# A state-space layer's complex products: two engines and two pieces, or one engine and four pieces

**Profiler page.** How to read it: one execution, slowest core, us unless ns; L and a number is a source line. 1 busy time by engine, 2 the same in 40 slices (tenths; PEclk the granted TensorE clock), 3 DMA queues, 4 the chain that set the end, 5 groups by cost and what they waited for, 6 DMA issues and landing times. The chain is left out here.

```text
span 1742.3 us, 37855 instructions
## 1 busy us (share of the span) xinstructions
PE 1312.9 (75%) x13364; PEld 1132.0 (65%) x13365; DVE 1058.1 (61%) x3271; ACT 642.2 (37%) x1547; POOL 586.3 (34%) x628
## 2 busy tenths in 40 slices
PE   0348688699999994679765166999974689999980
PEld 0348566588789993558654144777754579999980
DVE  8992444577143441843599744777729866666655
ACT  0010233242234442225677244666601434444430
POOL 5470000133357762307200110211103047777760
PEclk9999999599999997789988677999965799999995
DMA  1000000400167875641266585555206047778747
GB/s 53 1 1 2 19 1 0 179 2 1 53 200 255 260 246 130 173 121 28 83 275 262 219 263 155 163 159 169 80 10 244 0 157 259 256 258 258 236 132 242
DMA packets 129117, 244.01 MB, mean 140 GB/s; under 512 B 24374, under 2 KB 97950, under 8 KB 126680
## 3 DMA queue, kind: packets, MB, share of 16 engines
q1 hardware_dynamic: 113248, 211.82, 37.4%
q0 software_dynamic: 15360, 29.54, 4.7%
q10 hardware_dynamic: 376, 0.88, 0.2%
HBM read 184.50 MB, written 70.11 MB: 146 GB/s over the span
## 5 line engine op out<-in xcount | busy, mean ns | idle before, releaser
L1424 POOL DMA_INDIRECT ex_xg<-moe_rows,moe_idcols x160 | 171.9, 1075 | 99.1 <-ACT ex_y L1519 64.0
L1894 PE MATMUL bi_ps<-positions,bi_spread 64*32 64x128 f32 x4128 | 139.8, 290 | 65.0 <-ACT bi_spread L1904 50.1
L1430 POOL DMA_INDIRECT moe_picked<-ex_y,moe_tocols x160 | 162.6, 1016 | 61.4 <-issue 46.6
L1894 PEld LDWEIGHTS bi_ps<-positions,bi_spread 64*32 64x32 f32 x4128 | 119.9, 115 | 85.1 <-ACT bi_spread L1904 60.2
L1459 PE MATMUL ex_pg<-ex_xT,ex_w 128*128 128x128 f32 x1280 | 169.1, 275 | 0.0
L1459 PE MATMUL ex_pl<-ex_xT,ex_w 128*128 128x128 f32 x1280 | 169.1, 275 | 0.0
L1471 PE MATMUL ex_py<-moe_wd,ex_mid 128*128 x640 | 164.9, 380 | 1.2 <-DVE ex_mid L1570 0.7
L1459 PEld LDWEIGHTS ex_pl<-ex_xT,ex_w 128*128 128x128 f32 x1280 | 155.8, 192 | 0.0
L1459 PEld LDWEIGHTS ex_pg<-ex_xT,ex_w 128*128 128x128 f32 x1280 | 155.7, 192 | 0.1
L2349 ACT ACTIVATE a_pr<-a_sc,a_nm 128x257 f32<-128x257 f32 x256 | 115.5, 500 | 108.4 <-DVE a_nm L2294 108.2
L412 PE MATMUL s_ps<-s_x,s_q 64*64 64x32 f32 x1024 | 66.4, 311 | 105.1 <-DVEq L360 103.7
(11 more groups left out here) (444 smaller groups left out, 2664.8 us busy)
## 6 DMA issues: line engine op xcount, KB each, us to landing
ex_w<-in_m_w SPq DMA_DIRECT2D x160, 515.0 KB
a_bt<-attn_bias SPq DMA_DIRECT2D x64, 516.0 KB, 5.9
attn_bias<-bi_T SPq DMA_DIRECT2D x14, 2322.0 KB
out_yg<-moe_picked SPq DMA_DIRECT2D x32, 256.0 KB, 4.7
pj_yg<-moe_picked SPq DMA_DIRECT2D x24, 240.0 KB, 6.3
moe_wd<-in_m_down SPq DMA_DIRECT2D x1, 3840.0 KB
ex_xg<-moe_rows,moe_idcols POOLq DMA_INDIRECT x160
moe_picked<-ex_y,moe_tocols POOLq DMA_INDIRECT x160, 3.9
```

What stands on the lines that cost most here:

```text
L1424: nc.gpsimd.indirect_dma_start(xg[t % R][:], None, m.table, bass.IndirectOffsetOnAxis(idcols[:, t:t + 1], 0), bounds_check=m.NTOK - 1, oob ...
L1430: nc.gpsimd.indirect_dma_start(m.picked, bass.IndirectOffsetOnAxis(tocols[:, t:t + 1], 0), y[t % RY][:], None, bounds_check=m.K * m.NTOK - ...
L1894: last = nc.tensor.matmul(ps[s % 4][g * MB:(g + 1) * MB, i // 3, (i % 3) * NBK:(i % 3 + 1) * NBK], spread[s % 2][rw, c, i], pos[rw, table, ...
```

**Timings so far.**

| what | value |
|---|---|
| time, median of 3 runs | 1747.37 us |
| the profiled execution's time | 1744.12 us |
| its span in the profile | 1742.3 us |
| busy: PE, DVE, ACT, POOL | 75%, 61%, 37%, 34% |
| mean granted TensorE clock | 0.897 |
| 0 to 60 us: PE, DVE, POOL busy | 0, 51.26, 37.82 us |
| 60 to 200 us: PE, DVE, POOL busy | 81.07, 94.05, 37.93 us |

**Task.**

```python
dt = jnp.exp(log_dt)                              # H = 256
A = -jnp.exp(inv_A_real) + 1j * A_imag            # (H, N), N = 64 states
dtA = A * dt[:, None]
dA = (1.0 + dtA / 2) / (1.0 - dtA / 2)
C_term = C * B[None]                              # C is the input x: (8, H, N), complex
V = jnp.exp(jnp.log(dA)[:, :, None] * jnp.arange(256))
K = 2.0 * jnp.einsum('chn,hnl->chl', C_term, V).real
```

**Modification.** Z becomes 4, so that a piece has 32 columns. The parameters (the fraction dA and its powers of two) are prepared once for all 128 columns before the pieces, with 2B and -2B as a new tile `b2`. GpSimd's block in this stage is removed with its semaphores; the DVE multiplies both planes in one operation by the real and by the imaginary factor, and then adds and subtracts the cross terms. The first part of `x` is formed in the same way. The number of matmuls stays the same.

```diff
-    Z = 2
+    Z = 4
     HZ = HH // Z
...
+        b2 = sb("b2", [P, 2, HH])
         qt = sb("qt", [P, 2, NB // 2, HZ])
...
+            dt, er, a, b, am, bb, den, nr, rr, ii = (tmp[:, n] for n in range(10))
+            V.scalar_tensor_tensor(a, er, -0.5, dt, ALU.mult, ALU.mult)
...
+            V.tensor_scalar(b2[:, 0], prm[:, 3], 2.0, None, ALU.mult)
+            own(V.tensor_scalar(b2[:, 1], prm[:, 4], -2.0, None, ALU.mult))
+            dve.wait_ge(c_ld, 16)
+
             def operands(z):
                 zs = slice(z * HZ, (z + 1) * HZ)
-                dt, er, a, b, am, bb, den, nr, rr, ii = (tmp[:, n, zs] for n in range(10))
-                V.scalar_tensor_tensor(a, er, -0.5, dt, ALU.mult, ALU.mult)
...
                 for k in range(1, levels):
                     n = 1 << k
-                    if k > 1:
-                        dve.wait_ge(qim, z * (levels - 1) + k - 1)
-                    pr = pw[:, k, 0, zs].unsqueeze(1).to_broadcast([P, n, HZ])
-                    pi = pw[:, k, 1, zs].unsqueeze(1).to_broadcast([P, n, HZ])
-                    V.tensor_tensor(q[:, 0, n:2 * n, zs], q[:, 0, 0:n, zs], pr, ALU.mult)
-                    own(V.tensor_tensor(qt[:, 0, 0:n], q[:, 1, 0:n, zs], pi, ALU.mult))
-                    V.tensor_tensor(q[:, 0, n:2 * n, zs], q[:, 0, n:2 * n, zs], qt[:, 0, 0:n], ALU.subtract).then_inc(qre, 1)
-                    dve.wait_ge(qre, z * (levels - 1) + k)
...
+                    low, high = q[:, :, 0:n, zs], q[:, :, n:2 * n, zs]
+                    pr, pi = (pw[:, k, c, zs].unsqueeze(1).unsqueeze(1).to_broadcast([P, 2, n, HZ]) for c in range(2))
+                    V.tensor_tensor(high, low, pr, ALU.mult)
+                    own(V.tensor_tensor(qt[:, :, 0:n], low, pi, ALU.mult))
+                    V.tensor_tensor(high[:, 0], high[:, 0], qt[:, 1, 0:n], ALU.subtract)
+                    own(V.tensor_tensor(high[:, 1], high[:, 1], qt[:, 0, 0:n], ALU.add))
+
+                t = xt[:, :, :, zs]
+                cr, ci = (cin[:, c, :, zs].unsqueeze(1).to_broadcast([P, 2, B, HZ]) for c in range(2))
+                bz = b2[:, :, zs].unsqueeze(2).to_broadcast([P, 2, B, HZ])
+                sr, si = (pw[:, 6, c, zs].unsqueeze(1).unsqueeze(1).to_broadcast([P, 2, B, HZ]) for c in range(2))
+                for a_ in range(NA):
+                    xa = x[:, :, a_, :, zs]
+                    if a_ == 0:
+                        V.tensor_tensor(xa, cr, bz, ALU.mult)
+                        own(V.tensor_tensor(t, ci, bz, ALU.mult))
+                    else:
+                        V.tensor_tensor(xa, x[:, :, a_ - 1, :, zs], sr, ALU.mult)
+                        own(V.tensor_tensor(t, x[:, :, a_ - 1, :, zs], si, ALU.mult))
+                    V.tensor_tensor(xa[:, 0], xa[:, 0], t[:, 1], ALU.add)
+                    own(V.tensor_tensor(xa[:, 1], xa[:, 1], t[:, 0], ALU.subtract))
                 dve.sem_inc(xdone, 1)
...
-        @block.gpsimd
-        def _(pool):
-            G = nc.gpsimd
...
-                    G.tensor_tensor(q[:, 1, n:2 * n, zs], q[:, 0, 0:n, zs], pi, ALU.mult)
-                    own(G.tensor_tensor(qt[:, 1, 0:n], q[:, 1, 0:n, zs], pr, ALU.mult))
-                    G.tensor_tensor(q[:, 1, n:2 * n, zs], q[:, 1, n:2 * n, zs], qt[:, 1, 0:n], ALU.add).then_inc(qim, 1)
...
                     pe.wait_ge(xdone, z + 1)
-                    pe.wait_ge(qre, (z + 1) * (levels - 1))
-                    pe.wait_ge(qim, (z + 1) * (levels - 1))
```

More of the change, by code:

```diff
@@ L227, in s4_phase @@
         pt = [ph.ps(f"pt{n}") for n in range(4)]
[L228 to L231, removed]
+        ld, c_ld, cl, ex, own_v = (sem(n) for n in ("params_in", "c_in", "cls_in", "exps", "own_v"))
+        xdone, kdone, kcopied_v, kcopied_s, hdone = (sem(n) for n in ("xdone", "kdone", "kcopied_v", "kcopied_s", "hdone"))
         tdone, tcopied, edge = sem("tdone"), sem("tcopied"), sem("edge")
@@ L297, in _ @@
             dve.wait_ge(ex, 1)
+            dt, er, a, b, am, bb, den, nr, rr, ii = (tmp[:, n] for n in range(10))
+            V.scalar_tensor_tensor(a, er, -0.5, dt, ALU.mult, ALU.mult)
+            own(V.scalar_tensor_tensor(b, prm[:, 2], 0.5, dt, ALU.mult, ALU.mult))
+            V.tensor_scalar(am, a, -1.0, 1.0, ALU.mult, ALU.add)
+            V.tensor_tensor(bb, b, b, ALU.mult)
+            own(V.tensor_tensor(nr, a, a, ALU.mult))
+            V.tensor_tensor(den, am, am, ALU.mult)
+            own(V.tensor_tensor(nr, nr, bb, ALU.add))
@@ new lines, in _ @@
+            V.tensor_tensor(den, den, bb, ALU.add)
+            own(V.tensor_scalar(nr, nr, -1.0, 1.0, ALU.mult, ALU.add))
+            own(V.reciprocal(den, den))
+            V.tensor_tensor(pw[:, 0, 0], nr, den, ALU.mult)
+            own(V.scalar_tensor_tensor(pw[:, 0, 1], b, 2.0, den, ALU.mult, ALU.mult))
+            for k in range(6):
+                r, i = pw[:, k, 0], pw[:, k, 1]
+                V.tensor_tensor(rr, r, r, ALU.mult)
+                V.scalar_tensor_tensor(pw[:, k + 1, 1], r, 2.0, i, ALU.mult, ALU.mult)
+                own(V.tensor_tensor(ii, i, i, ALU.mult))
+                own(V.tensor_tensor(pw[:, k + 1, 0], rr, ii, ALU.subtract))
@@ L299, in operands @@
+            V.tensor_copy(q[:, 0, 1], pw[:, 0, 0])
+            V.tensor_copy(q[:, 1, 1], pw[:, 0, 1])
+            V.tensor_scalar(b2[:, 0], prm[:, 3], 2.0, None, ALU.mult)
+            own(V.tensor_scalar(b2[:, 1], prm[:, 4], -2.0, None, ALU.mult))
+            dve.wait_ge(c_ld, 16)
             def operands(z):
                 zs = slice(z * HZ, (z + 1) * HZ)
-                dt, er, a, b, am, bb, den, nr, rr, ii = (tmp[:, n, zs] for n in range(10))
-                V.scalar_tensor_tensor(a, er, -0.5, dt, ALU.mult, ALU.mult)
@@ L303, in operands @@
[L303 to L320, removed]
@@ L321, in operands @@
-                V.tensor_copy(q[:, 0, 1, zs], pw[:, 0, 0, zs])
-                own(V.tensor_copy(q[:, 1, 1, zs], pw[:, 0, 1, zs]))
-                dve.sem_inc(pwr, 1)
                 for k in range(1, levels):
                     n = 1 << k
-                    if k > 1:
-                        dve.wait_ge(qim, z * (levels - 1) + k - 1)
-                    pr = pw[:, k, 0, zs].unsqueeze(1).to_broadcast([P, n, HZ])
-                    pi = pw[:, k, 1, zs].unsqueeze(1).to_broadcast([P, n, HZ])
-                    V.tensor_tensor(q[:, 0, n:2 * n, zs], q[:, 0, 0:n, zs], pr, ALU.mult)
-                    own(V.tensor_tensor(qt[:, 0, 0:n], q[:, 1, 0:n, zs], pi, ALU.mult))
-                    V.tensor_tensor(q[:, 0, n:2 * n, zs], q[:, 0, n:2 * n, zs], qt[:, 0, 0:n], ALU.subtract).then_inc(qre, 1)
-                    dve.wait_ge(qre, z * (levels - 1) + k)
@@ L377, in _ @@
                         "p (t d) -> p t d", t=2)).then_inc(hdone, 1)
-        @block.gpsimd
-        def _(pool):
-            G = nc.gpsimd
[L382 to L391, removed]
-                    G.tensor_tensor(q[:, 1, n:2 * n, zs], q[:, 0, 0:n, zs], pi, ALU.mult)
-                    own(G.tensor_tensor(qt[:, 1, 0:n], q[:, 1, 0:n, zs], pr, ALU.mult))
-                    G.tensor_tensor(q[:, 1, n:2 * n, zs], q[:, 1, n:2 * n, zs], qt[:, 1, 0:n], ALU.add).then_inc(qim, 1)
-                    pool.wait_ge(qim, z * (levels - 1) + k)
         @block.tensor
```

**Effect.** The edit saved 2.6% of the run time.

The changed kernel took 1701.89 us, the median of 4 runs (1699.75 to 1703.66), beside 1747.55 us for the kernel before: a ratio of 0.9738, with a 95% interval of 0.9722 to 0.9755. It is faster by 45.7 us; the forecast was 36 us, and its range began at 1702 us, 0.1 us above what was measured. The profiled execution after took 1702.83 us, with a span of 1701.0 us.

The account below looks back on a forecast made before the run. The DVE chain was taken to set the state-space stage's time, with TensorE waiting for operands. Operands 20 us earlier plus a tail 17 us shorter made 37 us, giving 1711 us, between 1702 and 1722.

Parts of the forecast that it names:

- two rates: State-space products: 1.04 ns per element on DVE alone, 3.2 ns beside GpSimd, so GpSimd's half costs more than it saves.
- the one fast product of 2048 elements: State-space products before the change: 2048 elements in 2.29 us, read as GpSimd not working beside the DVE, against 6.62 us.
- The DVE's time without GpSimd: One piece after: q 12.4 us, x 6.4 us, 36 operations' added cost 4.7 us; 23.5 us, four times 94 us.
- The fear that the joint four-dimensional forms run at the slow rate: Rival in q: joint broadcasts at 3.2 ns per element without GpSimd, about 103 us more, ending near 1813 us; slower 0.03.
- The preparation: Parameters prepared once for all pieces: 40 operations of 128 columns, about 13 us, after a start at 9.5 us.
- The tail with four pieces: Last operands to first output transpose: a quarter of the matmuls left, 23 us instead of 39.84, 17 us less.
- the sum: State-space stage: last operands 20 us earlier plus 17 us less behind them, 37 us in all.
- simply move forward: Stages behind the state-space stage: earlier by 37 us, give or take a few for granted clock and load timing.

**Why the prediction was right in its direction and wrong in its size.**

**The main cause of the gain: on q, GpSimd and the DVE took turns, so GpSimd's half lengthened the DVE's chain instead of shortening it.** The forecast read two rates from the trace, 1.04 ns per element for the DVE alone and 3.2 ns beside GpSimd, and concluded that GpSimd's half costs more than it saves. That step was right. In the kernel before, a DVE product of 2048 elements that met GpSimd took 6.58 us, and some 4.4 us of it passed before GpSimd's operation had ended. With GpSimd's half put back into the changed kernel, and nothing else, the last operands came 22.2 us later and the kernel took 1727.3 us, beside 1701.9 and 1705.4 us for the changed kernel in its two timings. These 22 us are the largest single part of the 39.7 us by which the layer became shorter. Without GpSimd but with two pieces, as before, the layer ended at 157.4 us in place of 188.8: 31.4 us of the 39.7 are there without the four pieces (5.0 us of them by preparing the parameters once), and the four pieces bring the other 8.3.

**How they collide was left open by the forecast; the runs show turns of whole operations.** The forecast took the one fast product of 2048 elements (2.29 us) for a stretch in which GpSimd does not work. In the trace of the kernel before, GpSimd's product was under way in it: the DVE's ran from 37.63 to 39.92 us, GpSimd's started at 37.74 and lasted 6.54 us. It was GpSimd that stood still there: it ended 4.36 us after the DVE's. With 24 independent GpSimd operations of 512 elements beside it, 24 operations of the DVE grew by 0.94 to 1.10 us each, from 0.22 to 1.27 us at 64 elements and from 2.29 to 3.3 us at 2048. A rate of 3.2 ns per element is thus not a rate at all; it is 1.04 ns of the DVE and 2.13 ns (4.36 us for 2048) of GpSimd, one after the other, and it holds only where both operations have the same size. The Trainium skill, "SBUF — State Buffer", section "Who interferes with whom", states that a DVE instruction with two SBUF inputs contends with a GpSimd instruction that reads SBUF, and that the port pair the two share is an exclusive lock; the trace agrees, with the ends that alternate at 2.14 and 4.36 us.

**The DVE's time without GpSimd: right.** The forecast put a piece at 23.5 us and four at 94 us; the trace has 94.4 us, from 20.86 to 115.30. The fear that the joint four-dimensional forms run at the slow rate, which would have ended near 1813 us, didn't come true: 2.29 us for 2048 elements.

**The preparation was sized too high.** Forecast: 13 us from a start at 9.5 us. Measured: 10.7 us from 10.18 us; operations that don't wait for one another overlap a little (two of them start at 10.85 and 11.05 us, and each takes 0.28 us). The last operands came at 115.30 us in place of the forecast 116.5.

**The tail with four pieces: right.** Forecast: 23 us from the last operands to the first output transpose in place of 39.84; measured: 22.65 us, and 23.06 us in another execution of the same kernel. By itself the split is worth less than this, since smaller pieces cost the DVE 9.6 us of fixed time; with two pieces in the changed kernel the layer ended 8.3 us later and the kernel took 1713.8 us.

**The step that failed: the size of the sum, and that the whole time would follow it to within 9 us.** The forecast added 20 us by which the last operands come sooner and 17 us of shorter tail, and let the later stages "simply move forward" by this sum, 37 us. That gave 1711 us, with 9 to 11 us of room to either side. The layer itself ended 39.7 us earlier: the operands came 21.4 us sooner, the tail was 17.2 us shorter, and between the first transpose and the next stage, where the forecast let nothing change, another 1.1 us went. In another execution of the changed kernel the layer ended 38.5 us earlier. So the sum was 1.5 to 2.7 us too small; the preparation of the parameters alone ended 1.6 us sooner than forecast. The larger part of the miss, 6.0 of the measured 45.7 us, is not in the layer, and there the forecast let nothing change.

That the 6 us come from an earlier start of the later stages was tested and is not borne out: the layer shifted back by 40.7 us cost 40.6 us, and the changed kernel timed again was 40.2 us faster than before, not 45.7. The likeliest reading is scatter between timings, but that is argued and not shown: the interval of the first gain reaches from 42.8 to 48.6 us and leaves the layer's 39.7 out, that of the second from 37.2 to 44.3 us and holds it. In 28 further runs the kernel before took between 1739.2 and 1753.2 us, where the three runs known to the forecast lay within 2 us; the stages behind the layer took from 1549.9 to 1557.4 us in eight profiles. The second timing of the changed kernel, 1705.4 us, lies inside the forecast's range and the first, 1701.9 us, 0.1 us below it, so on which side of that end the time fell was chance. A gain of 40 us is the better statement of what the change does, and 9 us of room below the forecast was too little for one timing of four runs.

**What stays open.** The preparation once in place of twice (5.0 us less in the trace) and the joint form of x (2.2 us more with its smaller pieces) weren't run by themselves. What makes the later stages differ by some us between executions, and so where the 6 us of the first timing come from, wasn't followed.

**What to carry to other kernels.**

Before you give GpSimd half of an elementwise job, look whether the DVE's operations of the same shape become longer while GpSimd runs; if the ends of the two engines alternate, they take turns, and every product moved back to the DVE saves the difference of the two engines' own times (here 2.1 ns against 1.04 ns per element). A DVE operation that meets GpSimd pays one GpSimd operation, so short DVE operations beside long GpSimd ones suffer the most. These runs show it for fp32 operations with two input tensors, and for no others. And split the work for a shorter tail only as far as the fixed cost of the added operations allows: here 17.2 us of tail were bought for 9.6 us of DVE time.

**What the runs showed of the hardware that was not expected.**

- A DVE operation of 64 elements took 1.27 us beside GpSimd's products of 512 and 0.22 us alone; 24 operations of 64 to 2048 elements all grew by 0.94 to 1.10 us. The price of the company went by the length of GpSimd's operation (about 1.1 us) and not by the DVE's own.
- GpSimd's product of 2048 fp32 elements ends 4.36 us after the DVE's operation that it waited for; the DVE's takes 2.29 us. The Trainium skill, "GPSIMD Engine Reference", section "Elementwise — side-by-side cycle accounting", gives 4497 ns and 2293 ns for an addition of that size; the trace agrees, within 3% for GpSimd, whose product alone is in no trace here.
- The kernel before, unchanged, ranged over 14 us (1739.2 to 1753.2) in 28 runs on two chips, far more than the 2 us of its first three.
